# A Mamba and mixture-of-experts layer on eight cores: the shared pair of experts moved to the end, the projections of B and C between the halves of a pre-activation, fewer zero products

## What was changed

The two shared units are stored last in the weight arrays, so that the shared pair becomes pair 8 and the experts are pairs 0 to 7. The down product of the shared pair and `x2` are summed in one bank by `shared_down`, the last products of TensorE, and VectorE adds that bank to the output in `finish`, one instruction over all 256 columns. The residual is no longer multiplied with `1 / gb`; `gb_row` comes from a product of its own ahead of the first gate product, and ScalarE copies it after the second Silu. Down products have four banks instead of three and follow the gates in another pattern. VectorE weighs pairs 4 to 7, the last two of them after the multiplication with `gb_row`. `raw(0)` moves ahead of the router's group sums, the decay check from between `raw(6)` and `raw(7)` to before `raw(5)` and into SBUF.

In the front, TensorE does the first half of the far pre-activations, then the rows of B and C, then the second half; the spreading of B and C comes before the products for `mods` and the near pre-activations. VectorE multiplies `uB_near` ahead of the far softplus. The fillers `WARM[2]` and `WARM[3]` have 1 and 2 zero products instead of 2 and 4. The definitions of buffers and semaphores are left out here; `decayed` is a tile in SBUF, and `ps_gb_row` lies in bank 4.

```diff
@@ -49,26 +49,30 @@
 SG_RING = 4
 UP_BANK = [2, 3, 6, 7, 2, 3, 2, 3, 2]
 UP_BEFORE = [None, None, None, None, 0, 1, 4, 5, 6]
-DOWN_BANK = [5, 6, 7]
+DOWN_BANK = [4, 5, 6, 7]
 DOWN = len(DOWN_BANK)
 
 WEIGHED = 4
-WEIGHED_BEHIND = {4: (1,), 5: (2,), 6: (3,), 7: (4,)}
-LAST_STEPS = 2 * SUB * (PAIRS - 1 - WEIGHED)
+WEIGHED_BEHIND = {4: (0,), 5: (1,), 6: (2,), 7: (3,)}
+GB_BEHIND = 1
+
+DOWN_BEHIND = {3: (0,), 4: (1, 2), 5: (3,), 6: (4,), 7: (5,), 8: (6,)}
+LAST_STEPS = 2 * SUB * (PAIRS - 1 - WEIGHED) + 1
+PLAIN = 2
 
 FRONT_PE = ["xc_far", "xc_near", "var_far", "mod", "var_near", "taps", "pre_w", "in_far", "conv_far", "in_near", "gates",
-            "conv_near", "pre_far", "rows", "mods", "pre_near", "B_near", "C_and_CB", "S", "B_far", "res_w", "bound_u", "bound_state"]
+            "conv_near", "rows", "pre_far", "B_near", "mods", "pre_near", "C_and_CB", "S", "B_far", "res_w", "bound_u", "bound_state"]
 FRONT_ACT = ["c_exp", "sq_far", "sq_near", "lnv_far", "rstd_far", "lnv_near", "rstd_near", "w_pre", "abs_pre", "u1_far",
              "u0_far", "z", "u1_near", "u0_near", "A", "abs_far", "exp_far", "one_far", "mods", "ln_far", "abs_near", "exp_near",
              "one_near", "ln_near", "a_far", "abs_in", "abs_B", "w_res", "w_skip", "a_near0", "a_near1", "a_one0", "a_one1"]
 FRONT_DVE = ["warm", "c_den", "c_inv", "c", "mod", "one_ca", "live", "xn_far", "h_far", "edge", "bias_live", "w_conv", "xn_near", "h_near",
              "far0", "far1", "far2", "far3", "near0", "near1", "near2", "near3", "rows", "cross", "CB",
-             "lost_far", "base_far", "delta_far", "uB_near", "uC", "uzS", "zC", "uB_far", "lost_near", "base_near", "delta_near",
-             "d_far", "d_near", "t_direct", "scan0", "scan1", "hz0", "hz1", "t_one0", "t_one1", "inv_gb"]
+             "uB_near", "lost_far", "base_far", "delta_far", "uC", "uzS", "zC", "uB_far", "lost_near", "base_near", "delta_near",
+             "d_far", "d_near", "t_direct", "scan0", "scan1", "hz0", "hz1", "t_one0", "t_one1"]
 FRONT_POOL = ["ones", "eps", "minus_one", "ident0", "ident", "center0", "center", "A_neg", "uz", "one_cb", "sign0", "sign", "size0", "size", "gates",
               "scaled0", "scaled1", "zuC", "p0", "p1"]
 MID_PE = ["xc", "var", "x2", "logits"]
-MID_ACT = ["sq", "lnv", "rstd", "h_hi", "h", "x2", "explog"]
+MID_ACT = ["sq", "lnv", "rstd", "h_hi", "h", "x2", "explog", "gb_row"]
 MID_DVE = ["xs", "h_lo", "combine"]
 ROUTER_STEPS = 28
 
...
@@ -439,19 +436,21 @@
                     project_gate().then_inc(front_pe.step("gates"), 1)
                     project_conv(NEAR).then_inc(front_pe.step("conv_near"), 1)
                     act_wait("u0_far")
-                    project_delta(FAR).then_inc(front_pe.step("pre_far"), 1)
+                    project_delta(FAR, 0)
                     act_wait("u0_near")
                     pe.wait_ge(w_scan, 16)
                     from_u(ps_rows[0:2 * ROW, 0:OWN + 1], lambda k: w_BC[:, k], slice(OWN - 1, TOK)).then_inc(front_pe.step("rows"), 1)
-                    pe.wait_ge(w_mods, 16)
-                    mod_vectors(ps_mods, w_mod, 4).then_inc(front_pe.step("mods"), 1)
-                    project_delta(NEAR).then_inc(front_pe.step("pre_near"), 1)
+                    project_delta(FAR, 1).then_inc(front_pe.step("pre_far"), 1)
 
                 def own_scan():
                     rows = bc[ROW:2 * ROW, 1:OWN + 1]
                     dve_wait("rows")
                     spread(ps_Bnear, 0, rows).then_inc(front_pe.step("B_near"), 1)
                     spread(ps_CC[:, 0:OWN], NS, rows)
+                    pe.wait_ge(w_mods, 16)
+                    mod_vectors(ps_mods, w_mod, 4).then_inc(front_pe.step("mods"), 1)
+                    project_delta(NEAR, 0)
+                    project_delta(NEAR, 1).then_inc(front_pe.step("pre_near"), 1)
                     dve_wait("CB")
                     spread(ps_CC[:, OWN:], NS + 1, cross[ROW:2 * ROW, 1]).then_inc(front_pe.step("C_and_CB"), 1)
                     mm(ps_S, direct[ROW:2 * ROW], cross[ROW:2 * ROW, 0]).then_inc(front_pe.step("S"), 1)
...
@@ -536,37 +535,35 @@
                 def project_down(t, q):
 
                     pe.wait_ge(raw_ready, t * PAIRS + q + 1)
+                    if q == 0:
+                        pe.wait_ge(mid_act.sem, mid_act.done("gb_row", t))
+                        if t == 0:
+                            pe.wait_ge(w_big[2], 16)
                     if q == 1:
                         pe.wait_ge(router, t * ROUTER_STEPS + ROUTER_READ)
-                    if DOWN < q <= DOWN + WEIGHED:
-                        pe.wait_ge(weighed_ready, t * WEIGHED + q - DOWN)
-                    if q > DOWN + WEIGHED:
-                        pe.wait_ge(summed, t * LAST_STEPS + 2 * SUB * (q - DOWN - WEIGHED))
-                    if t == 0 and q >= WEIGHED + 2:
-                        pe.wait_ge(down_scaled, q - WEIGHED - 1)
+                    if q >= DOWN:
+                        pe.wait_ge(weighed_ready, t * WEIGHED + q - DOWN + 1)
+                    if t == 0 and q >= WEIGHED + PLAIN:
+                        pe.wait_ge(down_scaled, q - WEIGHED - PLAIN + 1)
                     for i in range(2):
                         for s in range(SUB):
-                            last = mm(tokens_of(down_bank(q, i), i * SUB + s), tokens_of(act_o[:, q], i * SUB + s), w_down[:, unit(q) + i])
-                        if q == PAIRS - 1 and i == 0:
-                            last.then_inc(last_half, 1)
-                            pe.wait_ge(sg_ready, (t + 1) * PAIRS)
+                            last = mm(tokens_of(ps_down[q % DOWN], i * SUB + s), tokens_of(act_o[:, q], i * SUB + s), w_down[:, unit(q) + i])
                     last.then_inc(down_ps, 1)
 
-                def unrouted_sum(t):
-
-                    pe.wait_ge(mid_act.sem, mid_act.done("explog", t))
+                def shared_down(t):
+
                     pe.wait_ge(mid_act.sem, mid_act.done("x2", t))
+                    pe.wait_ge(summed, t * LAST_STEPS + 2 * SUB)
                     for s in range(SUB):
                         mm(tokens_of(ps_acc, s), tokens_of(x2[:], s), ident[:], start=s == 0, stop=False)
-                    mm(tokens_of(ps_acc, SUB), gb_bounded.broadcast_to([P, P]), ident[:], start=False, stop=False)
-                    pe.wait_ge(raw_ready, t * PAIRS + 1)
+                    pe.wait_ge(raw_ready, (t + 1) * PAIRS)
                     if t == 0:
-                        pe.wait_ge(w_big[2], 16)
+                        pe.wait_ge(down_scaled, PAIRS - WEIGHED - PLAIN)
                     for i in range(2):
                         for s in range(SUB):
-                            last = mm(tokens_of(ps_acc, s), tokens_of(act_o[:, 0], i * SUB + s), w_down[:, i],
+                            last = mm(tokens_of(ps_acc, s), tokens_of(act_o[:, PAIRS - 1], i * SUB + s), w_down[:, unit(PAIRS - 1) + i],
                                       start=False, stop=i == 1 and s == SUB - 1)
-                    last.then_inc(acc_ready, 1)
+                    last.then_inc(down_ps, 1)
 
                 def tail(t):
                     residue = hz if t == 0 else yg
...
@@ -579,23 +576,23 @@
                     mm(ps_x2, w_res[:, 1, 1], residue[:, 1], start=False).then_inc(mid_pe.step("x2"), 1)
                     if t == 0:
                         zeros(bank[0], WARM[4])
+                    mm(ps_gb_row, gb_bounded.broadcast_to([P, P]), ident[:])
                     pe.wait_ge(mid_act.sem, mid_act.done("h_hi", t))
                     first_gates(t)
                     pe.wait_ge(mid_act.sem, mid_act.done("h", t))
                     for i in range(SUB):
                         last = mm(ps_logits[:, i * EXPERTS:(i + 1) * EXPERTS], h2[:, i * P:(i + 1) * P], w_router[:])
                     last.then_inc(mid_pe.step("logits"), 1)
-                    for q in range(3):
-                        gate_up(t, q)
-                    unrouted_sum(t)
-                    for q in range(3, PAIRS):
+                    for q in range(PAIRS):
                         gate_up(t, q)
                         if q == PAIRS - 1 and t == 0:
                             pe.wait_ge(check_dve, CHECK_STEPS)
+                            pe.wait_ge(sg_ready, PAIRS - 1)
                             mm(ps_check[0:1, 0:1], bound[:, 16:17], ones[:, 0:1]).then_inc(check_pe, 1)
-                        project_down(t, q - 2)
-                    for q in range(PAIRS - 2, PAIRS):
-                        project_down(t, q)
+                        for behind in DOWN_BEHIND.get(q, ()):
+                            project_down(t, behind)
+                    project_down(t, PAIRS - 2)
+                    shared_down(t)
 
                 def run(r):
                     def a_wait(step):
...
@@ -775,15 +772,15 @@
 
                 def weigh(t, q):
 
-                    act.wait_ge(down_ps, t * (PAIRS - 1) + q)
-                    if q == 1:
```

(121 more changed lines are left out.)

## What the kernel has to compute

```python
h = layernorm(x) * (1 + ca) + sa
xs, res = split(h @ in_proj)
u = silu(causal_conv4(xs)); dt, B, C = split(u @ x_proj)
delta = softplus(dt @ dt_proj + dt_b); A = -exp(A_log)
h_t = exp(delta * A) * h_{t-1} + delta * B * u        # 16 states per channel
y = sum_n h_t[n] * C[n] + u * D
x = x + ga * ((y * silu(res)) @ out_proj)
h = layernorm(x) * (1 + cb) + sb
scores = sigmoid(h @ router_w.T)                       # 16 experts in 4 groups
combine = top-4 experts in the top-2 groups, weights normalised, times 2.5
routed = sum_e combine[e] * (silu(h @ gate_e) * (h @ up_e)) @ down_e
shared = (silu(h @ sh_gate) * (h @ sh_up)) @ sh_down   # two more units of the same size
x = x + gb * (routed + shared)
```

## Baseline

| | us |
|---|---|
| median of 3 runs (lowest, highest) | 70.16 (69.91, 70.17) |
| time of the profiled execution | 70.17 |
| its span on the slowest core | 68.5 |
| TensorE busy (share of the span) | 62.1 (91%) |
| VectorE busy | 46.1 (67%) |
| ScalarE busy | 37.9 (55%) |
| GpSimd busy | 29.5 (43%) |
| granted TensorE clock, mean of the cores | 0.988 to 1.000 |

### Its profile

The page is one execution under the profiler, slowest core; times in us unless marked ns, Lnnn a source line. Parts: engine busy times, 40 slices in busy tenths (PEclk is TensorE's granted clock), DMA queues, the critical chain, the costliest instruction groups (busy, mean ns, idle before and its releaser), DMA issues.

```text
span 68.5 us, 1405 instructions; the slowest of 8 cores (67.5 to 68.5 us)
## 1 busy us (share of the span) xinstructions
PE 62.1 (91%) x370; PEld 50.7 (74%) x370; DVE 46.1 (67%) x135; ACT 37.9 (55%) x78; POOL 29.5 (43%) x43
## 2 busy tenths in 40 slices
PE   2999999999999999999998999999999999999200
PEld 0337786888677668789866849999999999999000
DVE  0002069888137999999998655688997368876960
ACT  0511489583987795799952566930532995630000
POOL 3400000000085686006919999999101976390000
PEclk9999999999999999999999999999999999999999
DMA  0692699999998100000000000000000000000003
GB/s 0 127 284 53 173 131 281 290 296 301 323 328 323 36 5 0 0 0 0 0 0 0 5 0 0 0 10 0 0 5 0 0 0 10 0 0 5 10 5 81
DMA packets 1947, 5.28 MB, mean 77 GB/s; under 512 B 336, under 2 KB 1104, under 8 KB 1552
## 3 DMA queue, kind: packets, MB, share of 16 engines
q1 hardware_dynamic: 1504, 4.89, 25.7%
q10 hardware_dynamic: 432, 0.26, 1.2%
HBM read 5.02 MB, written 0.13 MB: 75 GB/s over the span
## 4 chain that ended last, share of the span: by engine, by line
PE 81%; issue 4%; DVE 4%; POOL 3%; ACT 2%; DVEq 0%; POOLq 0%; ACTq 0%
PE bank L343 81%; DVE out_sb L1312 3%; POOL weighed L941 2%; ACT weighed L786 2%; POOL routed L943 1%; DVE out_sb L1321 1%; DVE unrouted L1318 1%; ACT sq L792 1%; DVEq L1303 0%; DVE warm L1086 0%; ACT work L811 0%; DVEq L294 0%; DVEq L1301 0%; DVEq L1309 0%; DVEq L1307 0%
## 5 line engine op out<-in xcount | busy, mean ns | idle before, releaser
L343 PE MATMUL bank<-warm 128*128 128x512 bf16 x32 | 10.2, 459 | 1.3 <-DVE warm L1086 1.3
L343 PE MATMUL bank<-w_down,work 128*128 128x128 f32 x72 | 9.4, 277 | 0.0
L811 ACT ACTIVATE work<-bank 128x512 f32<-128x512 f32 x9 | 5.3, 599 | 6.3 <-PE bank L343 6.3
L343 PEld LDWEIGHTS bank<-w_down,work 128*128 128x128 f32 x72 | 8.6, 192 | 0.1
L343 PEld LDWEIGHTS bank<-warm 128*128 128x128 bf16 x32 | 3.6, 118 | 5.6 <-issue 3.8
L1293 DVE TENSOR_TENSOR work<-work,bank 128x512 f32<-128x512 f32 x9 | 6.2, 684 | 2.1 <-ACT work L811 1.2
L908 POOL TENSOR_SCALAR A_neg<-A_pos 128x32 f32<-128x32 f32 x1 | 0.3, 292 | 16.5 <-ACT A_pos L749 16.5
L926 POOL TENSOR_TENSOR w_gate_lo<-w_gate,w_gate_hi 128x384 fp32r<-128x384 f32 x6 | 6.0, 1004 | 1.5 <-DVE scale L1155 1.5
L926 POOL TENSOR_TENSOR w_up_lo<-w_up,w_up_hi 128x384 fp32r<-128x384 f32 x6 | 6.6, 1107 | 0.0
L786 ACT ACTIVATE weighed<-bank,combs 128x128 f32<-128x128 f32 x16 | 4.6, 381 | 1.2 <-DVE combs L1287 1.2
L918 POOL TENSOR_TENSOR p_one<-a_one,delta 128x256 f32<-128x256 f32 x2 | 3.0, 1542 | 4.7 <-DVE t_direct L1141 4.7
(11 more groups left out here) (202 smaller groups left out, 151.8 us busy)
## 6 DMA issues: line engine op xcount, KB each, us to landing
w_gate<-w_gate_in SPq DMA_DIRECT2D x1, 1152.0 KB, 9.1
w_up<-w_up_in SPq DMA_DIRECT2D x1, 1152.0 KB, 12.1
w_down<-w_down_in SPq DMA_DIRECT2D x1, 1152.0 KB, 14.7
lates<-lates_in SPq DMA_DIRECT2D x1, 272.0 KB, 4.8
setup<-setup_in SPq DMA_DIRECT2D x1, 263.0 KB, 3.9
w_mod<-w_mod_in SPq DMA_DIRECT2D x1, 256.0 KB, 3.9
projs<-projs_in SPq DMA_DIRECT2D x1, 144.0 KB, 2.1
x_sb<-x ACTq DMA_DIRECT2D x1, 128.0 KB, 3.6
```

Of the source, the lines that this page charges most:

```text
L343: return nc.tensor.matmul(out, lhsT, rhs, start=start, stop=stop)
L811: A(sg[:, q % SG_RING], ps_g[q % 2][:], ACT.Silu).then_inc(sg_ready, 1)
```

## Timing with the edit

The edit cost 0.71% of the run time.

The changed kernel takes 70.69 us (median), the kernel before 70.16 us. The ratio is 1.0071 with a 95% interval of 1.0052 to 1.009: slower by 0.7%, about 0.5 us. Medians here are over all executions, the ratios leave out slow ones, such as one of the changed kernel of 78.09 us, in which two cores had a granted clock of 0.82 and 0.83.

The account below looks back on a forecast made before the run. The prediction took the end to be set by a chain of ScalarE, GpSimd and VectorE's serial weighing steps. With the front at 0, give or take 0.3 us, it summed 70.16 - 0.55 = 69.6 us, range 69.0 to 70.3.

Parts of the forecast that it names:

- the sum of the front: Whole front: later far softplus, early uB and three fewer zero products together change its length by 0, give or take 0.3 us.
- a delay of the far softplus: Front: the rows of B and C, 1.08 us, now delay the far softplus by some 0.65 us.
- the early product `uB_near`: Front, on a saturated VectorE: the early uB, 0.6 to 0.68 us, pays back the far softplus's delay.
- three zero products less: Front, TensorE: three fewer zero products, 0.26 us each, cover its new stalls.
- the end's gain: End, VectorE: four weighing steps less, 1.06 us, against one added addition, put at 0.5 us; 0.55 us won.
- The start of that chain: End chain: its start, set by router weights and then ScalarE's four weighings, moves by -0.2 to +0.3 us.
- The delay of the router's weights: Router: VectorE waits some 0.3 us at the experts' first product, so the weights come 0.3 to 0.7 us later.
- the idle time of ScalarE's four weighings: ScalarE's chain before the end: its gaps take up most of the weights' delay; without gaps it would end 0.2 us earlier.
- a way to this time: Front and end: streams pushed back 0.8 us or more, end chain 0.3 us late, 70.7 us; slower had chance 0.16.

## Afterwards

### Why the prediction was wrong

The forecast was 69.6 us, faster; the kernel took 70.69 us, slower than before by 0.7%. Times below are counted from the start of the near Silu of tile 1, the last event ahead of all changes (near are a core's own 256 tokens, far the 256 ahead of them).

**The main cause is the new order of the front, which costs 1.02 us.** From the near Silu to the Square ahead of the second layer norm it took 20.41 us before and 21.43 us after. With the old order alone put back in the changed kernel it took 20.41 us again, and the kernel 69.40 us, 1% faster than before. The step that failed was the sum of the front: it set a delay of the far softplus of 0.65 us against the early product `uB_near` (0.6 us saved on VectorE), let three zero products less cover TensorE's stalls, and came to zero. The new order made two chains late, and the later one set the time.

On VectorE, whose chain ended last, the 1.02 us are two things:

1. *0.43 us: the far softplus.* The delay was 1.03 us, not 0.65 us: its first sum started 4.67 us behind the near Silu before and 5.70 us after. The rows of B and C need the last near Silu, so TensorE waited for it (0.28 us), then did the rows (1.05 us) and only then the second half of the far pre-activations (1.12 us, not the 0.94 us of half the earlier run). It ended them 1.53 us later, of which ScalarE passed on 1.01 us, because before it had been busy loading a table (1.28 us) when they were ready. VectorE stood idle for 1.04 us ahead of the sum. 1.03 - 0.60 = 0.43 us, and `uC`, the next product, started 0.43 us later.

2. *0.59 us: a collision that was not seen.* The first sum of the near softplus, from two inputs in SBUF, took 1.28 us instead of 0.69 us, and `t_direct` behind it started 1.02 us late. In that time GpSimd ran `zuC`, its product of `uC` and `z`, 1.27 us, with both inputs in SBUF. ScalarE's copy of `mods` waits behind the far softplus; GpSimd's gates wait for `mods`, and `zuC` for the gates. So the delay of 1.03 us pushed `zuC` from 8.89 to 9.92 us, while the sum only moved from 10.03 to 10.46 us: it began when `zuC` was running, and ended 0.55 us after it. With `zuC` left out the sum took 0.68 us and `t_direct` started 0.59 us earlier. VectorE's product `uB_far`, one input of which lies in PSUM, ran under the same `zuC` in 0.67 us as ever. This is how the Trainium skill has it, page "SBUF — State Buffer": a VectorE instruction with two SBUF inputs contends with a GpSimd instruction that reads SBUF (section "Who interferes with whom"), and whoever comes second is blocked until the first is done (section "SBUF: two separate sides"). By that rule, the traces agree: stretched from 0.69 to 1.28 us with both inputs in SBUF, not stretched with one in PSUM.

On TensorE the same order cost 0.85 us. The near pre-activations started 1.68 us later (5.14 instead of 3.46 us), ScalarE's weight products (`w_skip`) 0.86 us later (12.01 instead of 11.15 us), and TensorE came to its products of `t_direct` 1.33 us late. With `zuC` left out TensorE no longer waited for VectorE, and the front was still 0.85 us longer than before. So the collision counts for 0.59 us on VectorE's chain, but taking it away alone gave only 0.17 us of the front.

**The forecast that three zero products less would cover TensorE's new stalls** failed as well: the 0.85 us are what was left with them gone. Yet in the changed kernel it was not what set the time. With all six zero products of the scan part taken out the front took 21.44 us, as with them, and TensorE waited 1.15 us for VectorE instead. Only with `zuC` and the zeros out did the front shorten by the full 0.59 us.

**The forecast of the end's gain held.** Four weighing steps less and one addition more were put at 0.55 us. From the product with `gb_row` to the store it took 3.87 us before and 3.36 us after, 0.51 us less. The start of that chain was put at -0.2 to +0.3 us, apart from the front. Counted from the Square it moved from 25.46 to 25.41 us. With the old front order the whole kernel stored 0.60 us earlier than before, and this is the gain that the forecast named.

**The delay of the router's weights was too small a term.** It was put at 0.3 to 0.7 us, from a wait of VectorE for the first Silu of the experts. That wait was 0.42 us, but with the old front order, where the front is as long as before, the weights came 36.75 - 35.74 = 1.01 us late. The rest is a second collision: since `gb_row` is now ready early, GpSimd multiplies `w_down` during the router and no longer behind it, and the comparison of pairs, both inputs in SBUF, took 1.25 us instead of 0.69 us. It did no harm to the forecast, since the idle time of ScalarE's four weighings took the delay up, as was foreseen. But it has taken that slack: with the new end the store follows the weights by 12.39 to 12.42 us in all five kernels that do not hold `w_down` back. When `zuC` was left out, the end gained 0.61 us though the front gained only 0.17 us; the comparison waited 0.04 instead of 0.56 us for `w_down`.

**The sum** is then 1.02 us lost in the front less 0.56 us won behind it (29.33 us from the Square to the store before, 28.77 us after), 0.46 us: the store moved from 49.74 to 50.20 us. The measured medians are 0.53 us apart. The forecast had named a way to this time, at a chance of 0.16 for slower: the later far softplus pushing the near pre-activations and ScalarE's weight products behind full streams by 0.8 us or more, and an end chain 0.3 us late, 70.7 us. The first half happened, and GpSimd's collision came on top of it. The second half did not happen, and the end's gain of 0.55 us was in that sum as well, so that its 70.7 us met the measured time partly by luck.

What stays open: what the end would gain without the second collision when the front is the old one. Making GpSimd's products of `w_down` wait for the router's weights, as before the change, brought the weights 0.54 to 0.57 us earlier. But it put GpSimd's work under VectorE's check of the decays, which the change had moved into SBUF, and this cost more (71.82 us or more, and 71.26 us in the median with the old front order). A kernel free of both was not tried.

### What to carry to other kernels

When a step on one engine is delayed, follow what the same delay does to the engines that wait for it, and lay their instructions beside VectorE's: a product on GpSimd that costs nothing where it stands may cover an instruction with two SBUF inputs once it is shifted by a microsecond, and then costs nearly all that it has left to run. A gain at the end and a loss in the front were joined in one change here; tried apart, the end alone was worth 1%. And before fillers are counted as cover or cost, see in the trace whether the engine waits just behind them; here six of them could go with no change in time, and the same six cost 0.42 us of the front once VectorE's collision was out of the way (21.26 against 20.84 us).

### What the runs showed of the hardware

How long VectorE was held had nothing to do with its own work: a step of 128x2 elements took 1.15 us instead of 0.16 us, the comparison of pairs 1.25 us instead of 0.69 us, the near softplus's sum 1.28 us instead of 0.69 us. What counted is what GpSimd had left to run when the step began: 1.12, 0.70 and 0.73 us. Each step became longer by 0.13 to 0.14 us less than that, and where GpSimd had 0.19 us left (`zuC` left out) the comparison took 0.73 us, 0.04 us more. So the end of such a step is set by when GpSimd ends. With `zuC` left out GpSimd's products of `w_down` ended 34.19 us behind the near Silu, with the zero products and without. VectorE came to the comparison of pairs at 34.00 us with them and at 33.51 us without, and the weights came at 37.17 us both times.

The clock of TensorE could fall to its lower level, 1.2 GHz, after TensorE had stood still. In the kernel that held `w_down` back this happened on seven of eight cores, after a wait of 1.85 us that all eight had; gate products of 0.40 us took 0.63 us, and the mean granted clock from 61 to 64 us was 0.62 on core 0. With the old front order and a wait of 1.87 us at the same place core 0 kept its clock and two cores of eight lost it. In the profiled execution of the changed kernel one core lost it in the front, with one wait of 0.28 us in the 5 us ahead. Timeline of that core, core 5, the near pre-activations:

```profile
21.18 3.54 PE L342 MATMUL bank<-u,w_pre 128*128 128x256 f32 x8
```

The eight products took 1.97 us on core 0. Core 5 stored 51.04 us behind its near Silu, 0.84 us later than core 0. This is a part of that one execution's 70.92 us, and not the cause of the result, since the other seven cores have the 1.02 us of the front at the full clock.

How often a core fell differs between the kernels. A mean granted clock of 0.976 or lower on some core was seen in none of 32 executions of the kernel before and in none of five with the old front order. It was seen in three of eight of the changed kernel, one of ten without `zuC`, one of five without the six zeros, five of ten without both, and in ten of the twelve with `w_down` held back. Only one such fall in the front is traced, so which part of the new order brings it on is not shown.
